# First keys of a transformer block formed by weight chunk, first loads issued together, attention output finished in halves of 256 columns

## What was changed

In block 0 the loads of the four first row tiles go to four places of their own, and weight chunks have six staging buffers instead of two; the first of them are issued without a wait, and the order of the work on ScalarE and VectorE is rearranged so that only two weight chunks are split before the first keys. Keys of head pairs 0 to 3 are formed together, chunk by chunk, in four PSUM buffers. The other weights are split two per gen in gens 4 to 7 and one per gen in 8 to 15; row tiles of block 1 are handled in gens 8 to 23, and a row tile's load is issued two gens earlier. The bias and the gate weights are split in block 1. Queries of the first two attention blocks are loaded in the sixth block, the last keys and values of the first pair earlier in the eighth, and scores may start before the last eviction. The division of a block's output is done as two additions (after steps 3 and 5) and two multiplications (after 7 and 9) of 256 columns, and its low part after steps 16 and 18; the counts that wait on these are doubled.

```diff
-        wst = [at("wst%d" % i, 184 * K1 + 4 * K1 * i, [128, D]) for i in range(2)]
+
+        xpro = [at("xpro%d" % i, 4 * K1 * i, [128, D]) for i in range(4)]
+        WPLACE = (184, 188, 16, 20, 24, 28)
+        wst = [at("wst%d" % i, o * K1, [128, D]) for i, o in enumerate(WPLACE)]
+        NW = len(WPLACE)
...
-            return (4 * (tb + 1) + j // 4, j % 4) if tb + 1 < NTB and j < 16 else (None, None)
-
-        def weight_chunk(tb, j):
-
-            return 8 + j if tb == 0 and j < 16 else None
+            i = j - 8 if tb == 0 else j
+            return (4 * (tb + 1) + i // 4, i % 4) if tb + 1 < NTB and 0 <= i < 16 else (None, None)
+
+        def weight_chunks(tb, j):
+
+            if tb > 0 or j < 4 or j >= 16:
+                return range(0)
+            return range(2 * j, 2 * j + 2) if j < 8 else range(j + 8, j + 9)
+
+        def x_place(L):
+
+            if L < 4:
+                return xpro[L], dXp[L], 16
+            return xst[L % 2], dX[L % 2], 16 * ((L - 4) // 2 + 1)
...
             def x_tile(L):
-                if L >= 2:
+                x, sem, _ = x_place(L)
+                if L >= 6:
                     e.wait_ge(vLn, L - 1)
-                e.dma_start(xst[L % 2][:, :], xin[L * 128:(L + 1) * 128, :]).then_inc(dX[L % 2], 16)
+                e.dma_start(x[:, :], xin[L * 128:(L + 1) * 128, :]).then_inc(sem, 16)
 
             def w_chunk(q):
                 c = q % 8
-                if q >= 2:
-                    e.wait_ge(vW, q - 1)
-                e.dma_start(wst[q % 2][:, :], WSRC[q][c * 128:(c + 1) * 128, :]).then_inc(dW[q % 2], 16)
+                if q >= NW:
+                    e.wait_ge(vW, q - NW + 1)
+                e.dma_start(wst[q % NW][:, :], WSRC[q][c * 128:(c + 1) * 128, :]).then_inc(dW[q % NW], 16)
 
             x_tile(0)
+            e.dma_start(ident[:, :], idn[:, :]).then_inc(dI, 16)
+            x_tile(1)
             w_chunk(0)
-            e.dma_start(ident[:, :], idn[:, :]).then_inc(dC, 16)
-            x_tile(1)
-            w_chunk(1)
+            x_tile(2)
+            x_tile(3)
+            for q in range(1, NW):
+                w_chunk(q)
             e.dma_start(gstg[:, :].rearrange("p (c g) -> p c g", c=DC),
                         gw[:, :].rearrange("(c dp) g -> dp c g", dp=128)).then_inc(dC, 16)
             e.dma_start(gbr[:, :], gb[:, :].broadcast_to([128, NE])).then_inc(dC, 16)
-            for r in (0, 32):
-                e.dma_start(bp32[r:r + 1, :], bp[:, :]).then_inc(dBp, 16)
-            x_tile(2)
-            w_chunk(2)
-            w_chunk(3)
-            x_tile(3)
-            for q in range(4, 8):
+            for q in range(NW, NW + 8):
                 w_chunk(q)
+            x_tile(4)
 
...
             for tb in range(NTB):
                 g0 = first_gen(tb)
                 for j, (kind, k) in enumerate(gens(tb)):
                     g = g0 + j
                     L, phase = side(tb, j)
-                    if phase == 0:
-                        x_tile(L)
-                    q = weight_chunk(tb, j)
-                    if q is not None:
-                        w_chunk(q)
+                    if phase == 2 and L + 1 < NLN:
+                        x_tile(L + 1)
+                    for q in weight_chunks(tb, j):
+                        if q + NW < len(WSRC):
+                            w_chunk(q + NW)
                     e.wait_ge(vG, g + 1)
                     o = ost[g % NOST]
                     if kind == "v":
@@ -289,26 +311,20 @@
                         dst = Kd if kind == "k" else Qd
                         e.dma_start(dst[k, :, :, tb * TB:(tb + 1) * TB],
                                     o[:, :].rearrange("p (z n) -> p z n", z=2)).then_inc(dS[g % NOST], 16)
+                    if tb == 1 and j == 0:
+                        for r in (0, 32):
+                            e.dma_start(bp32[r:r + 1, :], bp[:, :]).then_inc(dBp, 16)
                     if tb > 0 and j == 8:
                         stored(g0 - 1)
                         e.wait_ge(vBp, 1)
                         first_pair(tb - 1, dP0)
...
+                    if tb == NQB + 1 and j == 8:
+                        q_block(0)
+                        q_block(1)
+                    if tb == NTB - 1 and j == 13:
+                        stored(g0 + 11)
+                        first_pair(tb, dP7)
...
-                if j == 0:
+                if j == 0 and tb > 0:
                     e.wait_ge(vLo, 8 * (tb + 1))
-                if tb == 0 and (kind, k) in (("q", 0), ("v", (0, 0))):
-                    e.wait_ge(vW, 16 if kind == "q" else 24)
                 for c in range(DC):
-                    if tb == 0 and j == 0:
-                        e.wait_ge(vW, c + 1)
+                    if tb == 0 and j in (8, 16):
+                        e.wait_ge(vW, j + c + 1)
...
-            e.wait_ge(dC, 48)
+            def first_keys():
+
+                e.wait_ge(vLo, 8)
+                for c in range(DC):
+                    e.wait_ge(vW, c + 1)
+                    xs = slice(c * TB, (c + 1) * TB)
+                    for p in range(4):
+                        ws = slice(c * D + p * 128, c * D + (p + 1) * 128)
+                        r = mm3(psG[p][:, :], wkh[:, ws], wkl[:, ws], xth[0][:, xs], xtl[0][:, xs],
+                                c == 0, c == DC - 1)
+                        if c == DC - 1:
+                            r.then_inc(tG, 1)
+
+            e.wait_ge(dI, 16)
             for L in range(4):
                 transposes(L)
+            first_keys()
             for tb in range(NTB):
                 for j, (kind, k) in enumerate(gens(tb)):
-                    project(tb, j, kind, k)
+                    if tb > 0 or j >= 4:
+                        project(tb, j, kind, k)
                     L, phase = side(tb, j)
                     if phase == 2:
...
                 if n == 0:
+                    e.wait_ge(vG, NG)
...
-                e.wait_ge(vN, B + 1)
+                e.wait_ge(vN, 2 * (B + 1))
                 if B >= 1:
-                    e.wait_ge(vO, B)
+                    e.wait_ge(vO, 2 * B)
                 for t in range(4):
...
-            e.wait_ge(vIn, 1)
-            e.wait_ge(vG, NG)
             for k in range(NS // 2):
...
+                a.wait_ge(dW[q % NW], 16 * (q // NW + 1))
+                a.copy(WHI[q][:, wcols(q)], wst[q % NW][:, :]).then_inc(aW, 1)
+
+            def small_upper():
+                a.wait_ge(dC, 32)
+                a.copy(gwh[:, :], gstg[:, :]).then_inc(aBp, 1)
+                a.copy(identb[:, :], ident[:, :]).then_inc(aBp, 1)
+                a.wait_ge(dBp, 32)
+                for r in (0, 32):
+                    a.copy(bph[r:r + 1, :], bp32[r:r + 1, :]).then_inc(aBp, 1)
+
+            a.wait_ge(dI, 16)
             for L in range(4):
                 root(L)
+                if L % 2 == 1:
+                    weight(L // 2)
                 upper(L)
-                for q in (2 + 2 * L, 3 + 2 * L) if L < 3 else ():
-                    weight(q)
+            for q in range(2, 8):
+                weight(q)
...
+                    if tb == 1 and j == 2:
+                        small_upper()
...
-                    a.wait_ge(vN, B)
+                    a.wait_ge(vN, 2 * B)
...
-            a.wait_ge(tG, NG)
...
             v.memset(bpk[:, :], 0.0).then_inc(vIn, 1)
-            for q in range(2):
+            def small_lower():
+                v.wait_ge(aBp, 4)
...
+            stats_x(0)
+            norm_x(0)
+            stats_x(1)
+            lower(0)
+            norm_x(1)
+            weight(0)
+            stats_x(2)
+            lower(1)
+            norm_x(2)
+            stats_x(3)
+            lower(2)
+            norm_x(3)
+            weight(1)
+            lower(3)
+            for q in range(2, 8):
                 weight(q)
-            for L in range(4):
-                stats_x(L)
-                norm_x(L)
-                lower(L)
-                for q in (2 + 2 * L, 3 + 2 * L) if L < 3 else ():
-                    weight(q)
...
+                    if tb == 1 and j == 2:
+                        small_lower()
...
-            def part(o, w):
-                return bass.AP(ev, o, [[8 * 129, 128], [129, 8], [1, w]])
-
-            def scale_out(B):
-                v.wait_ge(aV, 2 * (B + 1))
...
-                v.drain()
-                v.reciprocal(rec[:, :], part(128, 1))
-                v.tensor_tensor(onr[:, :].rearrange("p (r f) -> p r f", r=8), part(0, 64), part(64, 64), ALU.add)
-                v.drain()
-                v.tensor_tensor(onr[:, :].rearrange("p (r f) -> p r f", r=8),
-                                onr[:, :].rearrange("p (r f) -> p r f", r=8),
-                                bass.AP(rec, 0, [[8, 128], [1, 8], [0, 64]]), ALU.mult).then_inc(vN, 1)
-
-            def out_lower(B):
+            def part(i, o):
+
+                return bass.AP(ev, i * 4 * 129 + o, [[8 * 129, 128], [129, 4], [1, 64]])
+
```

(138 more changed lines are left out.)

## What the kernel has to compute

```python
h = layernorm(x)
q, k, v = h @ Wq * scale, h @ Wk, h @ Wv          # per head
attn = softmax(q @ k.T);  out = attn @ v
x = x + swapaxes(out).reshape(B, N, 1024) @ Wp + bp
h = layernorm(x)
g = softmax(h @ gate_w + gate_b);  g = g * (g >= 0.1);  g = g / sum(g)
x = x + sum over 8 experts e of g[:, e] * (h @ expert_w[e] + expert_b[e])
```

## Baseline

| what | value |
|---|---|
| median of 3 runs | 4093.8 us |
| profiled execution: its own time; span of the slowest core | 4096.24 us; 4094.7 us |
| TensorE busy over the span | 3941.6 us (96%) |
| VectorE, ScalarE busy | 1942.6 us (47%), 1398.4 us (34%) |
| first key matmul starts | 59.11 us |
| matmuls from 196 to 965 us | 3602, of which TensorE is busy 760.40 us |
| last projection's eviction ends; first scores start | 972.6 us; 980.87 us |
| one split of a weight chunk on VectorE (wkl, 128x1024) | 1.22 us |
| statistics of a row tile on VectorE, start to end | 15.04 to 17.07 us |
| its normalization; two subtractions for its low part | 0.81 us; 2 x 0.69 us |
| from 973 to 990 us: TensorE busy; granted clock | 7.77 of 17 us; 0.60 |

### Its profile

How to read it: one execution, slowest core, us unless ns; L and a number is a source line. 1 busy time by engine, 2 the same in 40 slices (tenths; PEclk the granted TensorE clock), 3 DMA queues, 4 the chain that set the end, 5 groups by cost and what they waited for, 6 DMA issues and landing times.

```text
span 4094.7 us, 81485 instructions; the slowest of 8 cores (4080.5 to 4094.7 us)
## 1 busy us (share of the span) xinstructions
PE 3941.6 (96%) x34256; PEld 2128.6 (52%) x34256; DVE 1942.6 (47%) x2274; ACT 1398.4 (34%) x1620; POOL 0.2 (0%) x4
## 2 busy tenths in 40 slices
PE   4799999998999999999999999999999999999999
PEld 2344444444666666666666666554444444444444
DVE  4322222223888888888888888442232221112211
ACT  2211111113777777777777776111000000000000
POOL 0000000000000000000000000000000000000000
PEclk9899999999999999999999999999999999999999
DMA  3322222223010101010101010101000000001011
GB/s 111 99 77 64 66 71 79 73 67 88 7 51 7 53 12 53 12 53 12 54 12 48 7 48 4 61 12 31 29 24 21 24 31 29 21 22 31 24 49 52
DMA packets 121257, 173.22 MB, mean 42 GB/s; under 512 B 16938, under 2 KB 84650, under 8 KB 120004
## 3 DMA queue, kind: packets, MB, share of 16 engines
q1 hardware_dynamic: 120900, 168.01, 13.5%
HBM read 117.65 MB, written 50.33 MB: 41 GB/s over the span
## 4 chain that ended last, share of the span: by engine, by line
PE 91%; DMA 2%; DVE 2%; ACT 2%; DVEq 2%; issue 1%; SPq 0%; ACTq 0%
PE psS L447 16%; PE psP L377 12%; PE psP L378 12%; PE psP L379 12%; PE psO L471 12%; PE psG L377 6%; PE psG L378 6%; PE psG L379 6%; PE psO L473 5%; DVE pl L829 1%; ACT pb L657 1%; DMA wst<-wv 1%; DVEq L843 1%; DMA wst<-wq 1%; PE psT L389 1%
## 5 line engine op out<-in xcount | busy, mean ns | idle before, releaser
L829 DVE TENSOR_TENSOR pl<-pb 128x1024 bf16<-128x1024 f32 x1024 | 1212.7, 1222 | 286.6 <-ACT pb L657 286.2
L657 ACT ACTIVATE pb<-psS,negs 128x1024 f32<-128x1024 f32 x1024 | 1091.7, 1112 | 435.8 <-PE psS L447 435.6
L471 PEld LDWEIGHTS psO<-vb,pb 128*128 128x128 bf16 x8192 | 719.4, 97 | 251.3 <-issue 246.9
L471 PE MATMUL psO<-vb,pb 128*128 128x129 bf16 x8192 | 803.2, 221 | 37.7 <-DVE pl L829 35.9
L473 PE MATMUL psO<-vb,pl 128*128 128x65 bf16 x8192 | 782.3, 192 | 1.7 <-issue 1.7
L447 PE MATMUL psS<-qb,kb 64*128 64x512 bf16 x6144 | 764.2, 379 | 14.2 <-DMA qb<-Qd 9.8
L379 PE MATMUL psP<-weh,xl 128*128 128x512 bf16 x2048 | 776.2, 379 | 0.0
L378 PE MATMUL psP<-wel,xh 128*128 128x512 bf16 x2048 | 776.2, 379 | 0.0
L377 PE MATMUL psP<-weh,xh 128*128 128x512 bf16 x2048 | 776.2, 379 | 0.0
L473 PEld LDWEIGHTS psO<-vb,pl 128*128 128x128 bf16 x8192 | 726.7, 98 | 0.8 <-issue 0.4
L962 DVE SCALAR_TENSOR_TENSOR acc<-psP,s_all,acc 128x512 f32<-128x512 f32 x256 | 192.2, 751 | 1025.8 <-PE psP L379 1025.6
(11 more groups left out here) (112 smaller groups left out, 2288.2 us busy)
## 6 DMA issues: line engine op xcount, KB each, us to landing
est<-we SPq DMA_DIRECT2D x128, 256.0 KB, 2.6
xst<-xin SPq DMA_DIRECT2D x32, 512.0 KB, 4.1
Kd<-ost SPq DMA_DIRECT2D x64, 256.0 KB, 2.5
Vd<-ost SPq DMA_DIRECT2D x64, 256.0 KB, 2.3
kb<-Kd SPq DMA_DIRECT2D x7, 2048.0 KB, 8.7
vb<-Vd SPq DMA_DIRECT2D x7, 2048.0 KB, 18.1
Qd<-ost SPq DMA_DIRECT2D x32, 256.0 KB, 2.4
qb<-Qd SPq DMA_DIRECT2D x32, 256.0 KB, 3.2
```

The costliest lines, as they stand in the source:

```text
L471: e.matmul(psO[bank][:, col:col + 129], ph(b, s, t), v[:, o:o + 129], start=(c == 0 and col == 0), stop=False)
L657: a.activation(pb[n % 4].bitcast(F32)[:, :], psS[n % 2][:, :], AF.Exp, bias=negs[:, 0:1], scale=0.125).then_inc(aE, 1)
L829: v.tensor_tensor(pl[b][:, :], pb[b].bitcast(F32)[:, :], pb[b][:, 1:2048:2], ALU.subtract).then_inc(vP, 1)
```

## Forecast, written ahead of the run

TensorE was taken to set the end almost everywhere, so only its idle or slowed places could win: 29 + 37 - 3 + 11 + 33 = 107 us, giving 3986 us, range 3970 to 4010.

## Measured

Change in run time: -2.7%.

The changed kernel takes 3985.18 us (median of 4 runs, the lowest 3984.11), against 4094.31 us for the kernel before in the same comparison: a ratio of 0.9734, 95% interval 0.9711 to 0.9756.

The account below looks back on a forecast made before the run.

Parts of the forecast that it names:

- the start: Before the first key matmul: keys start near 30 us instead of 59 us, saving 29 us.
- block 0: From 100 to 196 us: hidden weight loads save about 37 us, less 2.9 us for one added wait.
- the query load: Waiting of 9.8 us for the query load and the slower clock after it go, together about 11 us.
- attention: Waits of 35.9 us for the split, following the division done in one piece: halves remove about 33 us.
- the added wait of 2.9 us for the last row tile: Block 1's last row tile now ends in the last gen, adding one wait of 2.9 us.
- the step that failed: In block 0, six staging buffers should hide the weight loads, saving about 37 us.
- the slower clock behind the gap: After the query load's 9.8 us of waiting: slower clock, counted with that waiting as about 11 us.
- The six insertions a block: In attention, the strongest opposing case: each stalls TensorE by 0.6 us, 115 us in place of 35.9, ending at about 4099 us.

## Looking back

### Why the prediction was right

**The total.** 3986 us was forecast, 3985.18 us measured, and the four terms are near too, on the slowest cores and in the mean of the eight: the start 29 us against 31.0 and 29.2, block 0 34 us net against 39.3 and 39.5, the query load 11 against 9.9 and 7.6, attention 33 against 30.7 and 37.4. That the total came out to 1 us is partly luck, as the errors of the terms cancel. The main cause of the faster time is that TensorE, which sets the end, lost its idle stretches in four places that have nothing to do with each other: against 4096.7 us for the kernel before in the same comparison, the kernel took 4030.3 us with the change in block 0 alone, about 10 us less than before with the queries loaded early alone, and 4057.5 and 4059.7 us with the division in halves alone. The three savings add up to 114 us (66 + 10 + 38) where all together won 110.6.

**The start.** The forecast took VectorE's work ahead of the first keys (27.70 us less six splits of weight chunks, about 20 us) and added 7 to 10 us for the first load and hand-overs. The first key matmul came at 28.1 us instead of 59.1, and VectorE was busy 19.6 us until then: the step held. Forming the keys chunk by chunk, the part of the change that looks most like its cause, is not: with the keys formed head pair by head pair and all else as changed the kernel took 3985.8 and 3987.5 us, and TensorE waited 0.3 us for a split (with six staging buffers; without them it was not tried). How much of the 31 us the loads without a wait won, and how much the new order on VectorE, was not separated.

**Block 0.** The forecast compared paces: 261 matmuls in 96 us where 56 us would do; now 440 run in the 96 us. The comparison held, but the sum did not use it exactly: 96 less 56 is 40 us, not 37, and with the added wait of 2.9 us for the last row tile, which came (13.5 us in five waits instead of 10.3 in four), 37 us net instead of the 34 in the sum, nearer to the 39.3 measured. The reason given, that six staging buffers hide the loads, was the step that failed: with two buffers, as before, and everything else as changed, the kernel took 3988.3 and 3990.5 us, and the last projection started 3.9 us later on average, so the four further buffers are worth about 4 of the 39 us. What took the time before was a closed loop of 7.5 to 8.8 us per projection (load, rounding, low part, eviction, store, next load), against 5.2 us of matmuls: 40.5 us lost in 14 turns. After the change a load is issued two or six chunks ahead of its split instead of in the same projection, which opens the loop, and the two buffers already there were enough for that. That it is this and not also the moved row tiles rests on the trace (turns without a row tile's load still took 7.8 us) and was not separated by a run.

**Queries.** The 9.8 us of waiting for the query load lay on the path: the first scores followed the last projection matmul by 0.3 us instead of 10.2, and the same with this part alone. For the slower clock behind the gap the forecast added about 1 us. From the first scores to those of the third pair of steps it now takes 8.30 us (900.73 to 909.03) instead of 9.09 (980.87 to 989.96), 0.8 us less. The slowest core before was also the one with the longest gap: on the others it was 6.2 to 9.3 us.

**Attention.** TensorE's waits for the low part of the exponentials, which VectorE splits off in pairs of two steps, went from 35.9 to 0.9 us, as forecast. The reason, that a piece of the division of a block's output must fit into the 0.55 us which VectorE has to spare in two steps, was too strict. In the changed kernel itself the first piece took 0.74 us without a wait, as the reciprocal stands before the half of the addition. With whole pieces of 0.78 and 0.70 us the kernel took 3983.8 and 3985.2 us, with the same 0.9 us of waits. The splits run ahead of TensorE. In the changed kernel a pair of splits and the first products of its two steps stand so:

```profile
1184.65 2.36 DVE L871 TENSOR_TENSOR pl<-pb 128x1024 bf16<-128x1024 f32 x2 [0.55 <-ACT pb L689]
...
1186.77 0.23 PE L501 MATMUL psO<-vb,pb 128*128 128x129 bf16 x1
...
1187.49 0.22 PE L501 MATMUL psO<-vb,pb 128*128 128x129 bf16 x1
```

The pair is done at 1187.01 us and TensorE takes up its second split at 1187.49 us, 0.48 us later. After a full pair a piece may then last about 0.55 + 0.48 = 1.03 us, between the two splits of a pair 0.48 us; this is an estimate from these rows. The old division stood between the two splits of a pair:

```profile
1234.28 1.23 DVE L829 TENSOR_TENSOR pl<-pb 128x1024 bf16<-128x1024 f32 x1 [0.74 <-ACT pb L657]
...
1237.04 3.49 DVE L829 TENSOR_TENSOR pl<-pb 128x1024 bf16<-128x1024 f32 x3
```

Its 1.53 us (1235.51 to 1237.04) exceed the 0.48 us by 1.05 us; the trace showed 1.09 us a wait (35.9 us in 33 waits). Cutting it into two whole pieces and moving them behind odd steps was enough. The six insertions a block that the forecast feared would cost 0.6 us each cost nothing that shows.

**What was not forecast.** Attention on the slowest core won 30.7 us, though 35.0 us of waits went. That core is the worst of the eight: it pauses for 12.6 us in all with no releaser in the profile, where the other cores do so for 3.4 to 11.1 us and the slowest core before for 4.8 us. In the mean of the cores attention won 37.4 us. The forecast had no term for such pauses, and its 33 us happened to lie between the two.

### What to carry to other kernels

Where a load is issued only after the work that the next piece of work waits for, look in the chain of waits for the closed loop and compare its period with the bound engine's work per turn: issuing the load ahead opens it, and more buffers may add little (here about 4 of 39 us). Before cutting side work of an off-path engine into smaller pieces, measure how early its regular results are taken up; the spare time between pairs and that lead together say where a whole piece may stand (here an estimated 1.03 us, tried up to 0.78).

### What the runs showed of the hardware

Cores with the same work end up to 14 us apart, and nearly all of that is in attention: first to last scores took 1525.9 us on core 2 and 1539.9 us on core 3 of the same execution of the changed kernel. Before, the cores lay 5 us apart in attention (1566.0 to 1571.0 us), and with the division in halves alone 4 us (1527.7 to 1531.8); why they spread in the changed kernel stays open. A window at the end of the loads of the next pair's keys and values (4 MB), on either core:

```profile
core 2: us, PE busy (x) PEld busy (x) DVE busy (x) ACT busy (x) POOL busy (x), PEclk, DMA share, GB/s
1300.00:1325.00 25.00, 24.27 (x361) 16.03 (x358) 20.18 (x20) 18.24 (x19) 0.00 (x0) 1.00 0.12 34
...
core 3: us, PE busy (x) PEld busy (x) DVE busy (x) ACT busy (x) POOL busy (x), PEclk, DMA share, GB/s
1300.00:1325.00 25.00, 22.38 (x315) 15.26 (x312) 17.55 (x17) 15.26 (x16) 0.00 (x0) 0.93 0.25 60
```

Core 3 runs 315 matmuls in place of 361, with one pause of 2.6 us without a releaser and a granted clock of 0.93. On core 3 such pauses come with each of the six such loads from 1095 us on, about 190 us apart, and all of its 12.6 us lie within 25 us of the start of one; from 2100 us to the end of attention, where no such load is left, there is none. That the instruction stream is what waits there is only a guess, and no run tested it. The Trainium skill ("Runtime: NRT & Kernel Launch", Instruction fetch mechanics) says that an engine's sequencer streams its instructions by a DMA queue of its own, at a cost mostly hidden; the profile's page does list two instruction queues (the larger with 279 packets, 4.57 MB), but no run shows which pause is theirs, or that any is.

The first nine key matmuls (512 columns) come 0.43 us apart and the following ones 0.215 us apart, behind a stretch in which TensorE was busy 7.76 of 28.1 us, although the granted clock of that stretch and of the nine matmuls (28.1 to 31.8 us) reads 1.00. The Trainium skill ("TensorE: Matmul & The Clock Gate", Wait — 56ns, not 53.3ns?) gives 426.7 and 215.7 ns for the two levels of 1.2 and 2.4 GHz; the spacing here agrees with it, and the column of the clock does not show it.
